# Two quantised feed-forward stages of a decoder: magnitudes by one pass over absolute values, and the rounding constant subtracted in ScalarE's copies

## The diff under test

The largest absolute value of a row is taken by one reduce with `apply_absolute_value`, where there were a maximum, a minimum and a merge of the two; the sums of |w| likewise, without a pass that writes |w| first. The rounded activations keep ROUND added; it is subtracted in ScalarE's two copies from PSUM to bf16, which become Identity with a bias of -ROUND from a new column UNROUND. The subtraction on VectorE and its clip at 127 are gone.

```diff
@@ set-up
+        UNROUND = sb("UNROUND", [P, 1])
...
+            pool.memset(UNROUND[:], -ROUND)
...
             act.wait_ge(inputs_loaded, 48)
+            act.wait_ge(setup_pool, 1)
@@ ScalarE, bit_ffn
-                act.activation(XQT, PS[7], ACT.Copy).then_inc(xqt_ready.sem, 1)
+                act.activation(XQT, PS[7], ACT.Identity, bias=UNROUND[:]).then_inc(xqt_ready.sem, 1)
...
-                    act.activation(HQT[:, i, :], PS[i], ACT.Copy).then_inc(hqt_ready.sem, 1)
+                    act.activation(HQT[:, i, :], PS[i], ACT.Identity, bias=UNROUND[:]).then_inc(hqt_ready.sem, 1)
@@ VectorE
             def magnitudes(src, k, n):
-                dve.tensor_reduce(AM[:, k, n], src, AX_X, ALU.max)
-                dve.tensor_reduce(QS[:, k, n], src, AX_X, ALU.min)
+                dve.tensor_reduce(AM[:, k, n], src, AX_X, ALU.max, apply_absolute_value=True)
 
             def factors(p, it, k, width):
                 dve.drain()
-                dve.scalar_tensor_tensor(AM[:, k, :], QS[:, k, :], -1.0, AM[:, k, :], ALU.mult, ALU.max)
                 rstd = rms(p, it, k, width)
...
             def rounded(t, k):
                 for i in range(GB):
-                    dve.tensor_scalar(t[:, i, :], t[:, i, :], QS[:, k, i:i + 1], ROUND, ALU.mult, ALU.add)
-                dve.drain()
-                for i in range(GB):
-                    yield dve.tensor_scalar(t[:, i, :], t[:, i, :], ROUND, 127.0, ALU.subtract, ALU.min)
+                    yield dve.tensor_scalar(t[:, i, :], t[:, i, :], QS[:, k, i:i + 1], ROUND, ALU.mult, ALU.add)
 
             def quantise_weights(p, value):
...
                 for m, n in enumerate(names):
-                    dve.scalar_tensor_tensor(WTMP[:, m, :], w(f"{p}.{n}"), -1.0, w(f"{p}.{n}"), ALU.mult, ALU.max)
-                dve.drain()
-                dve.tensor_reduce(WSC[:, 0, :], WTMP, AX_X, ALU.add).then_inc(wsum_ready, 1)
+                    ins = dve.tensor_reduce(WSC[:, 0, m:m + 1], w(f"{p}.{n}"), AX_X, ALU.add, apply_absolute_value=True)
+                ins.then_inc(wsum_ready, 1)
```

## The program it belongs to

```python
def _weight_quant(w):
    scale = 1.0 / jnp.clip(jnp.mean(jnp.abs(w)), 1e-05)
    return jnp.clip(jnp.round(w * scale), -1.0, 1.0) / scale

def _act_quant(x):
    scale = 127.0 / jnp.clip(jnp.max(jnp.abs(x), axis=-1, keepdims=True), 1e-05)
    return jnp.clip(jnp.round(x * scale), -128.0, 127.0) / scale

def _bitlinear(x, w):
    return jnp.einsum('bsi,oi->bso', _act_quant(x), _weight_quant(w))

# L0f: x + bitlinear(silu(bitlinear(n, w_gate)) * bitlinear(n, w_up), w_down), n = layernorm(x), 512 inner features
# L1f: x + bitlinear(gelu(bitlinear(n, w1) + b1), w2) + b2, with an RMS norm inside each bitlinear
```

## The kernel as it stood

| | |
|---|---|
| time, median of 3 | 1834.31 us (1831.24 to 1834.42) |
| the profiled execution's own time | 1829.58 us |
| its span in the trace | 1827.8 us |
| busy: TensorE, VectorE, ScalarE, GpSimd | 1253.5, 1221.3, 765.0, 155.1 us |
| granted TensorE clock, mean | 0.81 of full speed |

### Profiler output for the unedited kernel

One profiled execution on the slowest core, in us unless ns is written; L12 is line 12 of the kernel. 1 busy time (PEld: TensorE's weight loads), 2 busy tenths in 40 slices (PEclk: granted clock), 3 DMA queues, 4 the chain that ended last, 5 costly groups with the idle time before them and its releaser, 6 DMA issues.

```text
span 1827.8 us, 25228 instructions
## 1 busy us (share of the span) xinstructions
PE 1253.5 (69%) x8858; PEld 833.6 (46%) x8870; DVE 1221.3 (67%) x3005; ACT 765.0 (42%) x1410; POOL 155.1 (8%) x131
## 2 busy tenths in 40 slices
PE   5998889843599999889932488987889800001665
PEld 2555555522468888745521344554564400001444
DVE  2654557878656666577768667785773479994446
ACT  1444446633355445346534432665433413440221
POOL 2211003100000000021111000210000000000001
PEclk7888789976699999989955677999999955555678
DMA  3000300000000000000000000000001310001000
GB/s 113 13 13 13 135 7 7 8 1 0 1 1 1 1 1 6 2 12 7 7 1 0 0 1 7 7 7 1 0 0 38 75 37 0 1 0 52 12 6 23
DMA packets 28806, 28.12 MB, mean 15 GB/s; under 512 B 12192, under 2 KB 23456, under 8 KB 27808
## 3 DMA queue, kind: packets, MB, share of 16 engines
q1 hardware_dynamic: 28704, 26.76, 4.9%
HBM read 20.20 MB, written 6.55 MB: 15 GB/s over the span
## 4 chain that ended last, share of the span: by engine, by line
PE 45%; issue 23%; DVE 20%; ACT 7%; DVEq 2%; POOL 1%; DMA 1%; SPq 1%; POOLq 0%; ACTq 0%
PE PSA L993 3%; PE PSA L840 3%; PE PSA L830 3%; PE PSA L1278 2%; DVE BIG L2477 2%; PE PSA L680 2%; PE PSA L686 2%; PE PSA L663 2%; PE PSA L1010 2%; PE PSA L973 2%; ACT BIG L1480 2%; PE PSA L947 2%; PE PSA L959 2%; PE PSA L954 2%; DVE BIG L2469 1%
## 5 line engine op out<-in xcount | busy, mean ns | idle before, releaser
L1305 PE MATMUL PSA<-W,TMP 128*128 128x128 f32 x32 | 8.3, 441 | 215.5 <-DVE TMP L2499 215.5
L1487 ACT ACTIVATE QK<-PSA 128x512 f32<-128x512 f32 x192 | 104.7, 595 | 109.9 <-PE PSA L840 109.9
L526 POOL TENSOR_TENSOR RSTD<-VEPS,HALF 128x4 f32<-128x4 f32 x50 | 50.7, 1014 | 966.2 <-DVE VEPS L1798 966.2
L1917 DVE TENSOR_TENSOR BIG<-PSA,MX 128x1024 f32<-128x1024 f32 x96 | 117.6, 1225 | 10.9 <-PE PSA L840 8.0
L830 PE MATMUL PSA<-BIG 32*128 32x512 f32 x384 | 113.5, 680 | 14.8 <-DVE BIG L1917 13.7
L1913 DVE TENSOR_REDUCE MX<-PSA 128x8 f32<-128x1024 f32 x96 | 116.9, 1218 | 5.3 <-PE PSA L830 4.7
L1480 ACT ACTIVATE BIG<-BIG 128x1024 f32<-128x1024 f32 x96 | 101.7, 1060 | 25.2 <-DVE BIG L1917 25.2
L840 PE MATMUL PSA<-K,BIG 128*128 128x128 f32 x768 | 106.6, 284 | 6.4 <-ACT BIG L1480 4.8
L840 PEld LDWEIGHTS PSA<-K,BIG 128*128 128x128 f32 x768 | 90.3, 146 | 39.4 <-ACT BIG L1480 27.8
L1305 PEld LDWEIGHTS PSA<-W,TMP 128*128 128x128 f32 x32 | 7.1, 327 | 216.7 <-DVE TMP L2499 216.7
L1111 PE MATMUL PSA<-K,BIG 128*128 128x128 f32 x128 | 31.5, 412 | 107.8 <-DVE BIG L2151 107.8
(11 more groups left out here) (378 smaller groups left out, 3121.5 us busy)
## 6 DMA issues: line engine op xcount, KB each, us to landing
CTX<-in_ctx_t SPq DMA_DIRECT2D x16, 256.0 KB, 3.1
W<-in_w SPq DMA_DIRECT2D x1, 2048.0 KB, 7.4
W<-in_w SPq DMA_DIRECT2D x1, 1412.0 KB, 12.0
ROWS<-in_rows SPq DMA_DIRECT2D x1, 1232.0 KB, 8.7
scratch_q<-TMP SPq DMA_DIRECT2D x4, 256.0 KB, 2.0
W<-scratch_q SPq DMA_DIRECT2D x64, 16.0 KB
W<-in_w SPq DMA_DIRECT2D x2, 512.0 KB, 10.9
scratch_q<-BIG SPq DMA_DIRECT2D x4, 256.0 KB, 2.3
```

The lines of the kernel that those rows point to most:

```text
L526: pool.tensor_tensor(RSTD[:, 0, :], VEPS[:, 0, :], HALF[:], ALU.pow).then_inc(ln_rstd.sem, 1)
L1487: act.activation(PT[:, m % 2, c, :], PS[4 + c], ACT.Copy).then_inc(p_ready.sem, 1)
L1917: dve.tensor_tensor(tile(PH[:, m % 2, :], 8), s, last(high, P), ALU.subtract).then_inc(shifted.sem, 1)
```

## A guess before measuring

VectorE's serial chain was taken to bound the two quantised stages; 18 us from L0f's groups, 20 from L1f's and 6.5 once per stage gave -45 us, from 1834 to 1789 us, range 1780 to 1800.

## Measured

Change in run time: -2.3%.

The changed kernel takes 1790.35 us (median of 4, 1787.82 to 1792.34) against 1833.62 us before (median of 4): 43.3 us less, a ratio of 0.9765 with a 95% interval of 0.9748 to 0.9782. The profiled execution took 1790.74 us, its span is 1789.0 us. The two executions that were profiled lie 38.8 us apart, as that of before (1829.58 us) was 4.0 us faster than the median of its kernel.

The account below looks back on a forecast made before the run.

Parts of the forecast that it names:

- Passes of the minimum over HID: Quantised stages, per group: four minimum passes (0.59 us each) and their merge (about 0.25) go, 2.6 us in L0f, 2.5 in L1f.
- The tail in L0f: L0f groups: VectorE saves 3.0 us, but TensorE's down product ends late, so the gain is TensorE's 1.7 to 2.2.
- The tail in L1f: L1f groups: the product ends before its use, so VectorE's 3.0 us counts nearly whole, 1.7 in the last group.
- Once per stage: Weights and first input: the |w| pass goes (1.90 us), first input's quantising saves 1.5; both stages 6.5 us.
- ScalarE's copies: ScalarE's copies from PSUM in the quantised stages: they keep their 0.6 us.
- The strongest case for slower: Quantised stages: Identity's bias reloads ScalarE's table (1.28 us each), absolute reduce under half rate; near 1845 us, slower's chance 0.02.
- The rest of the program: The span outside the two quantised stages: forecast difference 0 us.

Follow-up runs that it names:

- the magnitudes alone: Kernel before with only the magnitudes changed (one reduce of absolute values, no merge, |w| not written first), rounding and copies as before: 1804.25 us, ratio 0.9861.
- the rounding alone: Kernel after with maximum, minimum, merge and written |w| put back; the constant still comes off in ScalarE's copies: 1811.56 us, ratio 0.9906.

## Review

### Why the prediction was right, and where its terms were off

The cause of the gain is the length of the serial chain inside the two quantised stages, from which VectorE's extra passes were taken: the stages became 44.55 us shorter in the trace (102.10 to 80.28 us and 108.26 to 85.53), against 43.3 us by the medians (1833.62 to 1790.35). With the magnitudes alone the kernel took 25.0 us less than before (13.2 and 14.7 us in the stages), with the rounding alone 17.7 us less (8.5 and 8.8), and by the stages the two add up to 45.2 us, the whole within 0.6.

- **Passes of the minimum over HID, the hidden activations.** The prediction took 2.6 us per group in L0f and 2.5 in L1f, from the distance of starts (0.59 us), not from the duration in the row (0.68). From the start of the first HID update to the start of scaling the second group of L0f went from 9.20 to 6.62 us, 2.58 less, and in the first group of L1f the stretch from the first reduce to scaling from 7.31 to 4.90, 2.41 less. Right. The reduce of absolute values costs what the plain one does (682 and 685 ns median for 128x512).
- **The tail in L0f** (from the scaling of HID to the update of X). The prediction said that VectorE would save 3.0 us but that TensorE's product would then come last, leaving 1.7 to 2.2. From scaling to the update of X the four groups gained 2.42, 1.53, 1.83 and 2.40 us, 2.05 on average. The idle time of VectorE ahead of the update rose from 0.27 to 0.40 us to between 1.00 and 1.75 in the first three groups. Right in cause and in mean, though two of the four lie outside that range. The spread goes with TensorE's clock: over these four stretches it was granted 0.69, 0.53, 0.63 and 0.68 of full speed after the change, high where the gain was large. In the second group the transposes of the fourth tile took 0.61 us before and 1.06 after, at the same work.
- **The tail in L1f.** VectorE was to bind there, so that nearly all of the 3.0 us counts, and the last group gains less. The whole groups gained 5.17, 5.25, 5.34 and 4.11 us against a forecast of 5.4 and 4.2; from scaling to the update of X alone it was 2.85, 2.78, 2.84 and 1.67.
- **Length or wait.** A kernel that does the subtraction again on VectorE, but after TensorE has its signal, separates the two ways of gaining. It took 1797.18 us, and its two stages are 12.0 us longer than after: 1.7, 2.3 and 2.3 us in the first three groups of L1f and nothing in its last, 1.9 in the first group of L0f and 0.7 to 1.2 in the later ones. Beside the kernel with the magnitudes alone, whose signal comes behind the subtraction, the earlier signal gains nothing in the first three groups of L1f (8.78 us from scaling to the update of X, for 8.76) and 1.1 us in the last, and 0.4 to 1.6 in the groups of L0f. So in L1f the pass counts by its length, except in the last group, where it counts by what it kept waiting; in L0f it counts by both.
- **Once per stage.** The weights and the first input were to save 3.25 us in each stage. They saved 3.34 and 2.86; in L1f VectorE sat 0.43 us idle ahead of one small instruction for which the trace shows no wait.
- **ScalarE's copies, the step that was wrong.** They were to keep their 0.6 us. They take 687 ns instead of 597, because the constant comes as a column: given as an immediate to Copy the same copies take 597 ns again, and elsewhere in the program a Gelu with immediates takes 597 ns on a tile of this size and a Relu with a bias column 687. The Trainium skill, "ScalarE: Activation LUTs", section "What ACT_TABLE_LOAD costs", puts a pointer operand of one column at about 93 ns. The trace agrees: the two kernels differ by 90. The first and the last copy of a group lie between transposes and products, so this was at most 0.18 us in each of 8 groups, 1.4 us. With the immediate the stages are 1.4 us shorter, but 1.0 of that is TensorE's clock in one group, and the other seven gain 0.4 together.
- **The strongest case for slower** was that Identity makes ScalarE reload its table and the absolute reduce runs at half rate. The line of the first copy has 6 table loads of 1283 ns before and after, and the copies of HID have none. The Trainium skill, "ScalarE: Activation LUTs", section "Table sets: the hidden batching unit", has identity and copy in every set. The trace agrees for the 32 copies of HID, which follow other functions without a load. The other half fell too: the absolute reduce takes 682 ns, the plain one 685.
- **The rest of the program.** The prediction had it unchanged. In the profiled executions the span outside the two stages is 5.8 us longer than before (1623.2 and 1617.4). The rows below show a part of it, the end of the attention of layer 2 and the start of the next cross-attention, before (first) and after (second), with the busy time of each engine and the granted clock:

```profile
1120.60:1135.60 15.00, 12.34 (x112) 6.96 (x110) 9.92 (x25) 2.13 (x3) 0.27 (x1) 0.80 0.05 18
```

```profile
1075.00:1090.00 15.00, 13.95 (x104) 8.26 (x102) 7.25 (x11) 2.13 (x3) 0.00 (x0) 0.57 0.01 2
```

  The program is the same there, and TensorE was granted 0.57 of full speed for 0.80 over about the same work (full speed being 2.4 GHz and half of it the lower level). At the matmul that ends that attention (line 1192 before, 1194 after) the lead over before was still 45.3 us; at the first moments of the cross-attention it was 42.8, at its end 40.2, and when the scan of layer 3 began (line 2477 before, 2474 after) 38.3. The kernel whose copies take an immediate, the same otherwise, was granted 0.85 in the same stretch and took 1617.5 us outside the stages, as before. With the magnitudes alone this was 1618.8 us, with the rounding alone 1616.6, with the late subtraction 1616.3. So this loss more likely belongs to the execution than to the change, though each figure comes from one execution. What makes TensorE miss its higher clock in that stretch was not settled. With the loss the two profiled executions differ by 38.8 us. The medians differ by 43.3 all the same, as the profiled execution of before was 4.0 us faster than the median of its kernel; where the others lost that time was not shown. So the forecast of the stages was right on its merits, and that the total came within 1.4 us of 1789 is in part luck.

### What to carry to other kernels

Where one engine's passes form a serial chain, price a removed pass by the distance between the starts of its neighbours, and then ask at the next meeting point which engine comes last: here 3.0 us saved on VectorE were worth 1.9 us a group on average where TensorE's product then came last, and 2.8 where VectorE still did. Moving a constant's subtraction into a copy that another engine makes anyway is nearly free, and as an immediate instead of a column it is free altogether. To tell whether a pass cost by its length or by what waited for it, put it back behind its signal.

### What the runs showed of the hardware

- A reduce with the absolute value taken on the way in runs as fast as a plain one: 682 ns median against 685 for a maximum and 676 for a minimum, 128x512 float32 to one column.
- ScalarE's copy of 128x512 from PSUM to bf16 takes 597 ns with an immediate bias or none and 687 ns with a bias column, whatever the function: a Gelu with immediates takes 597, a Relu with a bias column 687 (float32 out).
- The groups of one stage, the same work each, differ by up to 0.9 us in what they gained from scaling to the update of X (1.53 to 2.42), by where TensorE's granted clock rose: four float32 transposes of 128x128 take 1.06 us at the lower level (granted 0.50 of full speed) and 0.61 at the higher (1.00).
- VectorE showed 0.16 to 0.27 us of idle time ahead of the update of X even where it had nothing to wait for. That part was not filled: with 2.2 us more work ahead of it a wait of 1.75 us took up 1.5.
